# Attention with split-precision projections: the key and value products in five instead of six

### What does this kernel compute?

```python
x = x + xattn(layernorm(x), context)          # x (4, 256, 128), context (4, 512, 96)
x = x + ffn(layernorm(x))

def xattn(x, context):
    q, k, v = x @ Wq, context @ Wk, context @ Wv          # to 16 heads of 64
    attn = softmax(q @ k.T * 64 ** -0.5)                  # per head
    return (attn @ v) @ Wo + bo

def ffn(t):                                               # one expert
    y = t + relu(t @ w1 + b1) @ w2 + b2
    return (y - mean) * rsqrt(var + eps) * gamma + beta
```

### What was edited?

R is 2 * 96 - 128 = 64. The tiles of the high halves get 128 partitions. Their last 32 hold a copy of a further operand: `wk_hi` and `wv_hi` that of rows 64 to 95 of the low weights, `ctx_hi` that of its own rows 64 to 95. So one product of 128 rows sums high by high (96 rows) and 32 rows of low weights by high context. The second product, high weights by low context, stays as it was. What is left of low weights by high context are rows 0 to 63; for the keys they lie in partitions 0 to 63, and for the value piece they are copied to partitions 64 to 127 (`ctx_hi2`, `wv_lo2`). These two products of 64 rows stand one behind the other in the program, into two banks. This holds for units 7 to 27; units 0 to 6 and those without a value piece are as before. GpSimd issues nine DMA copies from SBUF to SBUF, and three of its tasks (the split of the context of batch 2, a normalisation and the sum with the bias) come some units later.

```diff
+    R = 2 * C - P
...
+        ctx_hi, ctx_lo = sb("ctx_hi", [P, NKB], F32R), sb("ctx_lo", [C, NKB], F32R)
+        wv_hi, wv_lo = sb("wv_hi", [P, INNER], F32R), sb("wv_lo", [C, INNER], F32R)
+        ctx_hi2, wv_lo2 = sb("ctx_hi2", [P, 2, NK], F32R), sb("wv_lo2", [P, INNER], F32R)
...
+        FIRST_STACKED = 7
+
+        def stacked(u):
+            return u >= FIRST_STACKED and has_piece(u)
...
+            def copy(dst, src, s_shifted):
+                nc.gpsimd.dma_start(dst, src.bitcast(F32)).then_inc(s_shifted, 16)
+
+            def shift_wk():
+                pool.wait_ge(wk_lo_made, 1)
+                pool.wait_ge(wk_rest, 1)
+                copy(wk_hi[C:P, :], wk_lo[R:C, :], wk_shifted)
+
+            def shift_wv():
+                pool.wait_ge(wv_lo_made, 1)
+                pool.wait_ge(wv_rest, 1)
+                copy(wv_hi[C:P, :], wv_lo[R:C, :], wv_shifted)
+                copy(wv_lo2[R:P, :], wv_lo[0:R, :], wv_shifted)
+
+            def shift_ctx(b, parts=(0, 1)):
+                k = cols(b, NK)
+                pool.wait_ge(ctx_rest, 2 * b - 1)
+                if 0 in parts:
+                    copy(ctx_hi[C:P, k], ctx_hi[R:C, k], ctx_shifted[b])
+                if 1 in parts:
+                    copy(ctx_hi2[R:P, b % 2, :], ctx_hi[0:R, k], ctx_shifted[b])
...
                 if u == 1:
+                    shift_wk()
...
                 if u == 5:
+                    shift_ctx(1)
+                if u == 6:
+                    shift_wv()
+                if u == 7:
+                    normalise_x(2)
+                if u == 8:
+                    x_and_bias()
+                if u == 9:
                     split_ctx(2)
-                if u == 6:
-                    normalise_x(2)
-                if u == 7:
-                    x_and_bias()
+                if u in (10, 11):
+                    shift_ctx(2, (u - 10,))
...
+                if u == 17:
+                    shift_ctx(3)
...
+            def most_of_k(u):
+                b, p = divmod(u, PAIRS)
+                c, k = cols(p, P), cols(b, NK)
+                nc.tensor.matmul(proj_bank[:, :], wk_hi[:, c], ctx_hi[:, k], start=True, stop=False)
+                nc.tensor.matmul(proj_bank[:, :], wk_hi[0:C, c], ctx_lo[:, k], start=False, stop=False)
+
+            def most_of_piece(b, half, kt):
+                k, c = slice(b * NK + kt * P, b * NK + kt * P + P), cols(half, HALF)
+                nc.tensor.matmul(pv_bank[:, :], ctx_hi[:, k], wv_hi[:, c], start=True, stop=False)
+                nc.tensor.matmul(pv_bank[:, :], ctx_lo[:, k], wv_hi[0:C, c], start=False, stop=False)
+
+            def rest_of_both(u, vb, half, kt):
+
+                b, p = divmod(u, PAIRS)
+                c = cols(half, HALF)
+                nc.tensor.matmul(proj_bank[:, :], wk_lo[0:R, cols(p, P)], ctx_hi[0:R, cols(b, NK)],
+                                 start=False, stop=True).then_inc(k_done, 1)
+                nc.tensor.matmul(pv_bank[:, :], ctx_hi2[R:P, vb % 2, cols(kt, P)], wv_lo2[R:P, c],
+                                 start=False, stop=True).then_inc(v_done, 1)
...
-                    project_k(u + 3)
+                    if stacked(u):
+
+                        if u == FIRST_STACKED:
+                            pe.wait_ge(wk_shifted, 16)
+                            pe.wait_ge(ctx_shifted[1], 2 * 16)
+                        most_of_k(u + 3)
+                    else:
+                        project_k(u + 3)
...
-                    value_piece(vb, half, kt, pv_bank)
+                    if stacked(u):
+                        if u == FIRST_STACKED:
+                            pe.wait_ge(wv_shifted, 2 * 16)
+                        if half == 0:
+                            pe.wait_ge(ctx_shifted[vb], 2 * 16)
+                        most_of_piece(vb, half, kt)
+                        rest_of_both(u + 3, vb, half, kt)
+                    else:
+                        value_piece(vb, half, kt, pv_bank)
```

More of the change, by code:

```diff
@@ L29, in xattn_ffn_kernel @@
     HALF = INNER // 2
+    R = 2 * C - P
     SCALE = DH ** -0.5
-    assert D == P and NK == 512 and TT == 2 and KT == 4 and FC == 4 and PAIRS == 8 and C <= P
+    assert D == P and NK == 512 and TT == 2 and KT == 4 and FC == 4 and PAIRS == 8 and R == DH
     with ExitStack() as ctx:
@@ L54, in xattn_ffn_kernel @@
         bo_b, b2_b, gamma_b, beta_b = (rows[:, k, :] for k in range(4))
-        ctx_hi, ctx_lo = sb("ctx_hi", [C, NKB], F32R), sb("ctx_lo", [C, NKB], F32R)
-        wv_hi, wv_lo = sb("wv_hi", [C, INNER], F32R), sb("wv_lo", [C, INNER], F32R)
+        ctx_hi, ctx_lo = sb("ctx_hi", [P, NKB], F32R), sb("ctx_lo", [C, NKB], F32R)
+        wv_hi, wv_lo = sb("wv_hi", [P, INNER], F32R), sb("wv_lo", [C, INNER], F32R)
+        ctx_hi2, wv_lo2 = sb("ctx_hi2", [P, 2, NK], F32R), sb("wv_lo2", [P, INNER], F32R)
         wq_hi, wq_lo = sb("wq_hi", [D, INNER], F32R), sb("wq_lo", [D, INNER], F32R)
-        wk_hi, wk_lo = sb("wk_hi", [C, INNER], F32R), sb("wk_lo", [C, INNER], F32R)
+        wk_hi, wk_lo = sb("wk_hi", [P, INNER], F32R), sb("wk_lo", [C, INNER], F32R)
         xnT_hi, xnT_lo = sb("xnT_hi", [D, N], F32R), sb("xnT_lo", [D, N], F32R)
@@ L105, in xattn_ffn_kernel @@
         ld_wo, ld_ffn, ld_rows = sem("ld_wo"), sem("ld_ffn"), sem("ld_rows")
+        wk_shifted, wv_shifted = sem("wk_shifted"), sem("wv_shifted")
+        ctx_shifted = [sem(f"ctx_shifted{b}") for b in range(B)]
         consts_made, ones_made = sem("consts_made"), sem("ones_made")
@@ L240, in split_ctx @@
                 pool.wait_ge(ld_ctx1, 16)
-                split(ctx_hi[:, cols(b, NK)], ctx_lo[:, cols(b, NK)], ctx_sb[:, cols(b, NK)], ctx_rest, 2 * b - 2)
+                split(ctx_hi[0:C, cols(b, NK)], ctx_lo[:, cols(b, NK)], ctx_sb[:, cols(b, NK)], ctx_rest, 2 * b - 2)
+            def copy(dst, src, s_shifted):
[16 more added lines that the diff above has]
+                    copy(ctx_hi2[R:P, b % 2, :], ctx_hi[0:R, k], ctx_shifted[b])
             def centre(dst, src, mv, s_made):
@@ L307, in _ @@
             pool.wait_ge(xn_made, TT)
-            low_half(ctx_lo[:, 0:NK], ctx_sb[:, 0:NK], ctx_hi[:, 0:NK], ctx_hi_made, ctx_lo_made)
-            low_half(wk_lo[:, lower], wk_sb[:, lower], wk_hi[:, lower], wk_hi_made, wk_lo_made)
-            low_half(wv_lo[:, lower], wv_sb[:, lower], wv_hi[:, lower], wv_hi_made, wv_lo_made)
+            low_half(ctx_lo[:, 0:NK], ctx_sb[:, 0:NK], ctx_hi[0:C, 0:NK], ctx_hi_made, ctx_lo_made)
+            low_half(wk_lo[:, lower], wk_sb[:, lower], wk_hi[0:C, lower], wk_hi_made, wk_lo_made)
+            low_half(wv_lo[:, lower], wv_sb[:, lower], wv_hi[0:C, lower], wv_hi_made, wv_lo_made)
             low_half(wq_lo[:, lower], wq_sb[:, lower], wq_hi[:, lower], wq_hi_made, wq_lo_made)
             pool.wait_ge(ld_wv[1], 16)
-            nc.gpsimd.tensor_copy(wv_hi[:, upper], wv_sb[:, upper]).then_inc(wv_rest_hi, 1)
+            nc.gpsimd.tensor_copy(wv_hi[0:C, upper], wv_sb[:, upper]).then_inc(wv_rest_hi, 1)
             norm(0, 2)
             pool.wait_ge(first_normed, 3)
-            low_half(wk_lo[:, upper], wk_sb[:, upper], wk_hi[:, upper], wk_rest_hi, wk_rest)
+            low_half(wk_lo[:, upper], wk_sb[:, upper], wk_hi[0:C, upper], wk_rest_hi, wk_rest)
             for u in range(UNITS):
@@ L323, in _ @@
                 if u == 1:
-                    low_half(wv_lo[:, upper], wv_sb[:, upper], wv_hi[:, upper], wv_rest_hi, wv_rest)
+                    shift_wk()
+                    low_half(wv_lo[:, upper], wv_sb[:, upper], wv_hi[0:C, upper], wv_rest_hi, wv_rest)
                 if u == 2:
@@ L426, in keep_hidden @@
                 ins.then_inc(hid_kept, 1)
-            high_half(ctx_hi[:, 0:NK], ctx_sb[:, 0:NK], ld_ctx0, ctx_hi_made)
-            high_half(wk_hi[:, lower], wk_sb[:, lower], ld_wk[0], wk_hi_made)
+            high_half(ctx_hi[0:C, 0:NK], ctx_sb[:, 0:NK], ld_ctx0, ctx_hi_made)
+            high_half(wk_hi[0:C, lower], wk_sb[:, lower], ld_wk[0], wk_hi_made)
             keep_k_hi(0)
-            high_half(wv_hi[:, lower], wv_sb[:, lower], ld_wv[0], wv_hi_made)
+            high_half(wv_hi[0:C, lower], wv_sb[:, lower], ld_wv[0], wv_hi_made)
             keep_xT()
@@ L437, in _ @@
             high_half(wq_hi[:, lower], wq_sb[:, lower], ld_wq[0], wq_hi_made)
-            high_half(wk_hi[:, upper], wk_sb[:, upper], ld_wk[1], wk_rest_hi)
+            high_half(wk_hi[0:C, upper], wk_sb[:, upper], ld_wk[1], wk_rest_hi)
             exp_tile(0, 0)
@@ L718, in project_k @@
                 c = cols(p, P)
-                three(dst[:, :], (wk_hi[:, c], wk_lo[:, c]),
-                      (ctx_hi[:, cols(b, NK)], ctx_lo[:, cols(b, NK)])).then_inc(k_done, 1)
+                three(dst[:, :], (wk_hi[0:C, c], wk_lo[:, c]),
+                      (ctx_hi[0:C, cols(b, NK)], ctx_lo[:, cols(b, NK)])).then_inc(k_done, 1)
             def value_piece(b, half, kt, dst=proj_bank):
                 k, c = slice(b * NK + kt * P, b * NK + kt * P + P), cols(half, HALF)
```

(4 more changed lines are left out.)

### What does the profiler show before the change?

One profiled execution on the slowest core, in us unless ns is written; L12 is line 12 of the kernel. 1 busy time (PEld: TensorE's weight loads), 2 busy tenths in 40 slices (PEclk: granted clock), 3 DMA queues, 4 the chain that ended last, 5 costly groups with the idle time before them and its releaser, 6 DMA issues.

```text
span 252.7 us, 6442 instructions
## 1 busy us (share of the span) xinstructions
PE 243.1 (96%) x2474; PEld 181.5 (72%) x2474; DVE 186.9 (74%) x471; ACT 192.4 (76%) x481; POOL 177.9 (70%) x217
## 2 busy tenths in 40 slices
PE   7898999999999999999999999999999999999973
PEld 2466777777778777777777787778777877877763
DVE  1688788888889768668888668678788668877345
ACT  3799888898886868896898568888688668986320
POOL 1858899999966449987588566854588674946952
PEclk9999999999999999999999999999999999999998
DMA  6970000000000000000000000000000000000000
GB/s 171 263 191 0 3 3 0 3 3 1 3 0 3 1 4 0 3 0 3 0 3 23 0 4 1 0 3 3 3 0 22 2 0 4 4 0 3 3 21 21
DMA packets 5582, 4.87 MB, mean 19 GB/s; under 512 B 496, under 2 KB 4592, under 8 KB 5552
## 3 DMA queue, kind: packets, MB, share of 16 engines
q1 hardware_dynamic: 5440, 4.26, 6.5%
q10 hardware_dynamic: 112, 0.20, 0.3%
HBM read 3.93 MB, written 0.52 MB: 18 GB/s over the span
## 4 chain that ended last, share of the span: by engine, by line
PE 89%; DVE 4%; DMA 2%; ACT 2%; POOL 1%; issue 1%; POOLq 0%; DVEq 0%
PE pv_bank L768 23%; PE score_bank L738 17%; PE ptr_lo L755 12%; PE ptr_hi L774 4%; PE ptr_lo L692 4%; PE proj_bank L692 3%; PE proj_bank L693 3%; PE proj_bank L694 3%; PE pv_bank L692 2%; PE pv_bank L694 2%; PE pv_bank L693 2%; DMA x_sb<-in_x 2%; PE ptr_hi L755 2%; PE ptr_hi L789 2%; PE ptr_hi L797 1%; PE ptr_lo L693 1%
## 5 line engine op out<-in xcount | busy, mean ns | idle before, releaser
L256 POOL TENSOR_TENSOR probs<-probs,rden 128x512 f32<-128x512 f32 x125 | 127.7, 1041 | 55.0 <-DVE rden L547 54.5
L402 ACT ACTIVATE probs<-score_bank,negmax 128x512 f32<-128x512 f32 x128 | 87.9, 687 | 13.0 <-DVE negmax L542 13.0
L542 DVE TENSOR_REDUCE negmax<-score_bank 128x1 f32<-128x512 f32 x128 | 84.2, 679 | 0.8
L557 DVE COPY probsT<-ptr_hi 128x512 f32<-128x512 f32 x63 | 43.2, 686 | 28.2 <-PE ptr_hi L755 27.7
L768 PE MATMUL pv_bank<-probsT,values 128*64 128x256 f32 x496 | 60.4, 385 | 0.0
L755 PEld LDWEIGHTS ptr_lo<-ident,probs 64*128 64x128 f32 x504 | 38.1, 138 | 16.9 <-issue 10.2
L755 PE MATMUL ptr_lo<-ident,probs 64*128 64x64 f32 x504 | 42.8, 225 | 1.3 <-POOL probs L256 0.7
L768 PEld LDWEIGHTS pv_bank<-probsT,values 128*64 128x64 f32 x496 | 32.7, 136 | 15.7
L755 PE MATMUL ptr_hi<-ident,probs 64*128 64x64 f32 x504 | 43.0, 225 | 0.0
L408 ACT ACTIVATE probsT<-ptr_lo 128x512 f32<-128x512 f32 x63 | 37.4, 594 | 3.0 <-PE ptr_lo L755 2.1
L755 PEld LDWEIGHTS ptr_hi<-ident,probs 64*128 64x128 f32 x504 | 38.1, 138 | 0.1
(11 more groups left out here) (160 smaller groups left out, 371.5 us busy)
## 6 DMA issues: line engine op xcount, KB each, us to landing
ctx_sb<-in_ctxT SPq DMA_DIRECT2D x1, 576.0 KB, 8.7
wq_sb<-in_Wq SPq DMA_DIRECT2D x2, 256.0 KB, 5.6
wo_sb<-in_Wo SPq DMA_DIRECT2D x1, 512.0 KB, 8.7
w_sb<-in_w SPq DMA_DIRECT2D x2, 256.0 KB, 7.5
wk_sb<-in_Wk SPq DMA_DIRECT2D x2, 192.0 KB, 5.7
wv_sb<-in_Wv SPq DMA_DIRECT2D x2, 192.0 KB, 5.8
x_sb<-in_x SPq DMA_DIRECT2D x1, 384.0 KB, 7.3
out<-out_sb SPq DMA_DIRECT2D x3, 128.0 KB, 2.2
```

Source lines behind the costliest of these rows:

```text
L256: nc.gpsimd.tensor_tensor(probs[:, u % 2, i, :], probs[:, u % 2, i, :], rden[:, u % 2, i:i + 1].to_broadcast([P, NK]), ALU.mult).then_inc( ...
L402: nc.scalar.activation(probs[:, u % 2, i, :], score_bank[i][:, :], ACT.Exp, bias=negmax[:, u % 2, i:i + 1], accum_out=den[:, u % 2, i:i + ...
L542: nc.vector.tensor_reduce(negmax[:, u % 2, i:i + 1], score_bank[i][:, :], AX_X, ALU.max, negate=True).then_inc(maxed, 1)
L557: nc.vector.tensor_copy(probsT[:, u % 2, :, :, cols(2 * qt + 1, DH)], src[:, :].rearrange("k (h t q) -> k h t q", h=2, t=KT)).then_inc(hi_ ...
```

### What were the times without the change?

| | |
|---|---|
| time, median of 3 | 254.43 us (254.26 to 254.64) |
| the profiled execution | 254.53 us, its span in the trace 252.7 us |
| TensorE busy (PE) | 243.1 us, 96% of the span |
| weight loads (PEld) | 181.5 us, 72%, overlap the products |
| VectorE (DVE), ScalarE (ACT), GpSimd (POOL) busy | 186.9, 192.4, 177.9 us |
| chain that ended last | PE 89%, DVE 4%, DMA 2%, ACT 2%, POOL 1% |
| granted clock of TensorE | 0.997 of full speed |

### Faster or slower?

The edit saved 1.3% of the run time.

The changed kernel takes 251.31 us (median of 16 executions) against 254.48 us before on the same chips: a ratio of 0.9866, with a 95% interval of 0.984 to 0.9892, or 3.2 us less. The span in the trace went from 252.7 to 249.4 us.

What follows compares the result with a forecast made beforehand. TensorE was taken as the bound in the steady part. 21 units times 0.23 us gives 4.8 us, less 0.3 us for q_lo waits and 0.3 us for copies, leaves 4.2 us: 250.2 us, between 249.3 and 252.4.

Steps and rivals of the forecast that it cites:

- two losses: Taken off the 4.8 us saved: 0.3 us for units already waiting for q_lo, 0.3 us for GpSimd's nine copies.
- TensorE bounds the kernel, and two 64-row products share a step: Steady part: TensorE busy all 6.39 us of a unit; five steps of 0.23 us remain in units 7 to 27.
- A first product over 128 rows instead of 96 costs nothing more: First product of keys and value piece: same pace per column as the 128-row products for q, so nothing counted.
- Going from full height to 64 rows costs 0.10 us, which moves ahead of the pair and does not double: Between 96-row products and 64-row transposes: the present 0.10 us was expected to move ahead of the pair, nothing added.
- 0.3 us is lost to units that wait for q_lo: Three units already wait for q_lo, 1.2 us in all; 0.3 us of the saving was taken off.
- 0.3 us for the copies of GpSimd: Nine copies issued by GpSimd: 0.3 us taken off; most issues fall into idle time, though 30 to 70 us is full.

### Why the forecast of a gain held, and which steps of it were mis-sized

The main cause, stated outright: TensorE is busy without a gap in the steady part. The first products of the keys and of the value piece, over 128 rows, take in 32 rows of what was the third, and the rests of the two third products, 64 rows each, run side by side in two halves of the rows. That takes a step of 0.23 us out of each of 21 units, 4.83 us, of which 2.84 us arrives. They start together (124.45 us both), and when both were put into the same half, units 7 to 27 grew from 150.24 to 154.24 us, beyond the 153.08 us of before. With the copies alone, and six products as before, the same stretch took 153.11 us. So the gain is the saved step, and the copies and the moved tasks have no part in it.

The forecast was 250.2 us, a gain of 4.2 us (21 steps less 0.6 us for two losses); the measured 251.31 us, a gain of 3.2 us, lies within its range of 249.3 to 252.4 us. The mechanism was right, and the losses were larger than allowed for. Step by step:

- **TensorE bounds the kernel, and two 64-row products share a step.** Right. With only one of the two left, units 7 to 27 took 150.19 us against 150.24, so the second is free.
- **A first product over 128 rows instead of 96 costs nothing more.** Right to within 0.01 us a step: from the first key product to the first product of the value piece it is 0.46 us in the changed kernel (123.42 to 123.88), two steps of 0.23. As a mean of the 12 units with no transpose of x or t and no hidden layer, though, the steps behind the first key product are 0.234 us with five products, and 0.228 us before and with the copies alone.
- **Going from full height to 64 rows costs 0.10 us, which moves ahead of the pair and does not double.** Mis-sized. The pair begins 0.33 us after the product in front, and the transposes 0.33 us after the pair, whose weights are loaded only as it starts. The transposes give back part of it: the first score comes 0.46 us after them instead of 0.52. Net it is 0.05 us per unit: with five products over the full height and no narrow one (the rest of the value piece left out), those 12 units gained 2.45 us in all, with the pair 1.89. The Trainium skill, TensorEngine Tiling (Array Packing), Key Properties, states that a change of tiling mode drains TensorE. The trace agrees: 0.10 us ahead of the pair, and no load brought forward across the change.
- **0.3 us is lost to units that wait for q_lo (the low half of the next queries).** Wrong in size and in name. The 1.2 us of waits that the view put down to q_lo was hardly lost: the load of the transposes stood 0.34 us behind the start of the last product in those three units, and 0.31 to 0.33 us in the others. But nine units lose 1.1 us of the step: they gained 0.95 us, not 2.07. They carry a transpose of x or t or the hidden layer as well, and the next transposes of the probabilities wait for more there than for the products. In four of them it is the hidden layer's activations: before the change these ended 0.36 us ahead of the transposes' weight load; afterwards it was 0.22 us, and no less. When the activations were halved in two of these units, they got 0.04 to 0.07 us shorter, and with five full-height products 0.10 to 0.13 us. When q_lo was made 0.13 us earlier in two others, nothing moved.
- **0.3 us for the copies of GpSimd.** Too much: with the copies and moved tasks alone, units 7 to 27 took 153.11 us against 153.08. GpSimd has 4.4 us more work, and waits 6.4 us less for rden (the reciprocal of the sum) between 70 and 230 us. Its own work has become close instead: in three of the nine units the product that makes the next probabilities ended 0.30 us ahead of the transposes' load before the change and with the copies alone, and 0.11 us after it.

Of 4.83 us, the whole step in 21 units, 2.84 us arrived. The change of height took 0.56 us, the nine units 1.12 us; 0.3 us in the other 12 units (0.03 us each) is missing with five full-height products too. About 0.02 of the 0.03 us is there in three steps that are 0.234 us instead of 0.228 us long; whether the 128 rows of the first products do this, no run settles. The 0.45 us by which the span shrank ahead of the changed units is put down to the loads at the start, and not to the change: among kernels that are alike there the start moves by 1.1 us.

What stays open is what holds the transposes in the other five of the nine units. In the three with a transpose of t it is likely GpSimd's product that makes their probabilities: it ends 0.114 to 0.117 us ahead of the load whether the pair, one narrow product or five full-height products stand in front, and also when q_lo comes early. In the two with a transpose of x it is likely the low half of the transposed x, which ends 0.23 us ahead in all these kernels. That was argued from the traces, not tried.

### What carries over to other kernels?

Where TensorE is the bound, the rest of two products with short contractions, put into two halves of the rows and two banks, costs one step instead of two; count the change of height with it, here 0.05 us net where narrow work follows anyway. Before counting a saved step in every unit, look in each kind of unit at what ends just ahead of the next stage: an eviction with a margin of 0.14 us gives out before a step of 0.23 us is gained. A wait that the profile names may not be the one that binds; a shortened eviction in a few units, with the same units of another batch as control, tells it from one profile. Where no run shortens anything, look for an end that keeps one distance from the waiting start in all kernels, as GpSimd's 0.11 us.

### What did the runs show of the hardware that was not expected?

- The two halves of the rows run apart from each other. With both narrow products in the lower half, transposes of the upper half, later in the program, started 0.33 us ahead of the second of these products (120.62 and 120.95 us). The Trainium skill, TensorEngine Tiling (Array Packing), Key Properties, says that tiles operate independently; the trace agrees.
- A delay of one half seems to stay. In the six units with a part of the hidden layer or a transpose of x, the loads of the upper half come 0.03 to 0.04 us after those of the lower (160.93 and 160.97 us in one), and the stretch from the first score to the first product with the values takes 2.08 to 2.10 us instead of 2.05 to 2.07. With the activations halved the loads came together (160.74 us), and it was 2.05 and 2.07 us. In the three units with a transpose of t it is 2.14 and 2.15 us; there the weight loads of the second transposes, too, start 0.11 us after GpSimd ends.
